# Output block, norm and FP4 block of a two-layer network: work reordered, and one norm's moments computed on ScalarE

## The edit

In `output_and_gelu` the Sqrt table of ScalarE is loaded at the start, the order on ScalarE and VectorE is changed, and the gain is applied by VectorE, with only the bias left on GpSimd. In `feed_forward` the sum and the sum of squared differences of the norm ahead of the FP4 part are taken by ScalarE passes with accumulation, where VectorE took them by its statistics instructions; the scale by 1/6 goes to GpSimd; the last item is settled, and its low part made, by VectorE; the steps at the end are listed in another order.

```diff
 output_and_gelu, ScalarE
-            for t in range(TT):
+            act.activation(root[:, :], ident[:, 0:1], ACT.Sqrt)
+            for t in range(6):
                 heads_high(t)
                 if t >= 1:
                     weights.copy(act, t - 1)
-                if t == TT - 2:
-                    deviation(0)
-            for t in range(half):
-                normalise(t)
-            weights.copy(act, TT - 1)
+            deviation(0)
+            heads_high(6)
+            weights.copy(act, 5)
+            normalise(0)
+            normalise(1)
+            heads_high(7)
+            normalise(2)
+            weights.copy(act, 6)
+            normalise(3)
+            weights.copy(act, 7)
             deviation(1)
             for t in range(half):
+                normalise(half + t)
                 tokens_high(t)
-                normalise(half + t)
 output_and_gelu, VectorE
+            def weigh(t):
+                dve.wait_ge(m.act_ready.sem, m.act_ready.at(t + 1))
+                dve.tensor_tensor(z[:, t, :], z[:, t, :], gamma, ALU.mult).then_inc(m.fo_weighted.sem, 1)
...
+            heads_low(6)
             centre(0)
-            measure(TT - 1)
+            measure(5)
+            heads_low(7)
+            measure(6)
+            weigh(0)
+            weigh(1)
+            measure(7)
+            weigh(2)
+            weigh(3)
             centre(1)
             for t in range(half):
+                weigh(half + t)
                 tokens_low(t)
 output_and_gelu, GpSimd
-                pool.wait_ge(m.act_ready.sem, m.act_ready.at(t + 1))
-                m.pchain.step(pool, pool.tensor_tensor(z[:, t, :], z[:, t, :], gamma, ALU.mult))
+                pool.wait_ge(m.fo_weighted.sem, m.fo_weighted.at(t + 1))
                 pool.tensor_tensor(z[:, t, :], z[:, t, :], beta, ALU.add).then_inc(m.ready.sem, 1)
 feed_forward, TensorE
             turn(pairs + 5)
             last_product(4)
+            turn(pairs + 6)
+            turn(pairs + 7)
+            last_product(5)
             turn_normed(0)
             turn_normed(1)
-            turn(pairs + 6)
-            last_product(5)
             turn_normed(2)
+            last_product(6)
             turn_normed(3)
-            last_product(6)
-            turn(pairs + 7)
-            turn_normed(4)
             last_product(7)
-            for t in range(5, TT):
+            for t in range(4, TT):
                 turn_normed(t)
 feed_forward, ScalarE
+            def in_moments(n):
+                chain = m.achain
+                tiles = (2 * n, 2 * n + 1)
+                act.wait_ge(m.fo_kept.sem, m.fo_kept.at(2 * n + 2))
+                for t in tiles:
+                    ins = act.activation(spread[:, t % 2, :], res[:, t, :], ACT.Identity,
+                                         accum_out=total[:, t:t + 1])
+                chain.step(act, ins)
+                chain.step(act, act.activation(mean[:, span(tiles)], total[:, span(tiles)], ACT.Copy, scale=-1.0 / D))
+                for t in tiles:
+                    ins = act.activation(spread[:, t % 2, :], res[:, t, :], ACT.Square, bias=mean[:, t:t + 1],
+                                         accum_out=square[:, t:t + 1])
+                ins.then_inc(m.variance.sem, 1)
...
+            in_moments(0)
             in_deviation(0)
...
+                if t + 1 == TT - 1:
+                    act.activation(root[:, :], ident[:, 0:1], ACT.Sqrt)
...
             high(items - 2)
+            high(items - 1)
             copy(items - 3)
 feed_forward, VectorE
             def keep(t):
                 dve.wait_ge(m.fo_weighted.sem, m.fo_weighted.at(t + 1))
-                step(dve, dve.tensor_tensor(res[:, t, :], z[:, t, :], res[:, t, :], ALU.add))
-                step(dve, measure(in_norm, t, res[:, t, :]))
-                if t % 2:
-                    steady(in_norm, m.variance, (t - 1, t))
+                dve.tensor_tensor(res[:, t, :], z[:, t, :], res[:, t, :], ALU.add).then_inc(m.fo_kept.sem, 1)
+
+            def in_steady(n):
+                tiles = slice(2 * n, 2 * n + 2)
+                dve.wait_ge(m.variance.sem, m.variance.at(n + 1))
+                dve.tensor_scalar(in_norm.rstd[:, tiles], square[:, tiles], 1.0 / D, EPS, ALU.mult, ALU.add)\
+                   .then_inc(m.evened.sem, 1)
...
-                dve.tensor_scalar(a, a, 1.0 / 6.0, 1e-12, ALU.mult, ALU.max)
+                if n == items - 1:
+                    dve.tensor_scalar(a, a, 1.0 / 6.0, 1e-12, ALU.mult, ALU.max)
...
             first_sum(5)
+            in_steady(1)
             in_centre(1)
             round_up(0)
...
             round_up(items - 1)
+            settle_last()
             last_sum(3)
+            for t in range(4):
+                out_measure(t)
             out_steady((0, 1, 2, 3))
+            low_last()
             last_sum(4)
+            out_measure(4)
             out_centre(1, (0, 1, 2, 3))
 feed_forward, GpSimd, settle(n)
+                a = amax[:, n % slots, 0:count]
+                pool.wait_ge(m.normed.sem, m.normed.at(n + 1))
+                m.pchain.step(pool, pool.tensor_scalar(a, a, 1.0 / 6.0, 1e-12, ALU.mult, ALU.max))
                 pool.wait_ge(m.rounded.sem, m.rounded.at(n + 1))
...
-            for n in range(pairs, items):
+            for n in range(pairs, items - 1):
                 settle(n)
                 low(n)
```

More of the change, by code:

```diff
@@ L150, in __init__ @@
         self.gate_made = signal("gate_made")
+        self.last_settled = signal("last_settled")
+        self.last_low = signal("last_low")
         self.up_made = signal("up_made")
@@ L159, in __init__ @@
         self.fo_kept = signal("fo_kept")
+        self.evened = signal("evened")
         self.down_made = signal("down_made")
@@ L1978, in output_and_gelu @@
         full = sb("gelu_out", [P, 2, BANK], F32)
+        root = sb("so_root", [P, 1], F32)
         product = Product(w, x, [P] * KC, D, None)
@@ L2143, in _ @@
             heads_low(0)
-            for t in range(1, TT):
+            for t in range(1, 6):
                 heads_low(t)
                 measure(t - 1)
+            heads_low(6)
             centre(0)
-            measure(TT - 1)
+            measure(5)
[6 more added lines that the diff above has]
+            weigh(3)
             centre(1)
             for t in range(half):
+                weigh(half + t)
                 tokens_low(t)
@@ L2169, in output_and_gelu @@
     weights.close()
-    for signal in (m.turned, m.high_done, m.low_done, m.products, m.evacuated, m.act_ready, m.ready, m.x_turned,
-                   m.x_high, m.x_low):
+    for signal in (m.turned, m.high_done, m.low_done, m.products, m.evacuated, m.act_ready, m.fo_weighted, m.ready,
+                   m.x_turned, m.x_high, m.x_low):
         signal.close(TT)
@@ L2291, in feed_forward @@
         inv = sb("ffn_inv", [P, FFN_BLOCKS], F32)
+        root = sb("ffn_root", [P, 1], F32)
+        spread = sb("in_spread", [P, 2, D], F32)
+        total = sb("in_total", [P, TT], F32)
+        square = sb("in_square", [P, TT], F32)
+        mean = sb("in_mean", [P, TT], F32)
         class Moments:
@@ L2345, in turn @@
             def turn(n):
-                pe.wait_ge(m.low_done.sem, m.low_done.at(n + 1))
+                if n < items - 1:
+                    pe.wait_ge(m.low_done.sem, m.low_done.at(n + 1))
+                else:
+                    pe.wait_ge(m.last_low.sem, m.last_low.at(1))
                 for part in range(2):
@@ L2458, in fo_normalise @@
                                scale=fo_norm.rstd[:, t:t + 1]).then_inc(m.fo_normed.sem, 1)
+            def in_moments(n):
[11 more added lines that the diff above has]
+                ins.then_inc(m.variance.sem, 1)
             def in_deviation(n):
-                deviation(in_norm, m.variance, m.deviation, n + 1, (2 * n, 2 * n + 1))
+                deviation(in_norm, m.evened, m.deviation, n + 1, (2 * n, 2 * n + 1))
             def normalise(n):
@@ L2477, in high @@
             def high(n):
-                act.wait_ge(m.quantised.sem, m.quantised.at(n + 1))
+                if n < items - 1:
+                    act.wait_ge(m.quantised.sem, m.quantised.at(n + 1))
+                else:
+                    act.wait_ge(m.last_settled.sem, m.last_settled.at(1))
                 if n >= split_slots:
@@ L2529, in _ @@
             turned_weights.copy(act, 4)
+            in_moments(1)
             in_deviation(1)
@@ L2537, in _ @@
             high(0)
+            in_moments(2)
             in_deviation(2)
@@ L2545, in _ @@
             magnitude(2)
+            in_moments(3)
             in_deviation(3)
@@ L2563, in _ @@
             out_normalise(1, (0, 1))
-            high(items - 1)
-            out_high(0)
-            out_high(1)
             copy(items - 2)
             out_normalise(1, (2, 3))
-            out_high(2)
-            out_high(3)
+            copy(items - 1)
+            for t in range(4):
+                out_high(t)
```

(61 more changed lines are left out.)

## What the kernel has to compute

```python
def _self_output(h, residual, w, b, g, be):
    h = h @ w + b
    h = h + residual
    mu = jnp.mean(h, axis=-1, keepdims=True)
    var = jnp.mean(jnp.square(h - mu), axis=-1, keepdims=True)
    return (h - mu) * jax.lax.rsqrt(var + LN_EPS) * g + be
...
    x = _self_output(sa, x, so_w, so_b, so_g, so_be)
    inter = jax.nn.gelu(x @ fi_w + fi_b, approximate=False)
    x = _self_output(inter, x, fo_w, fo_b, fo_g, fo_be)
...
def fp4_quant_dequant(x):          # blocks of 16 along the last dim
    scale = jnp.max(jnp.abs(xb), axis=-1, keepdims=True) / 6.0
    scale = jnp.maximum(scale, jnp.float32(1e-12))
    xn = xb / scale
    idx = jnp.searchsorted(_MID, jnp.abs(xn))
    q = _GRID[idx] * jnp.sign(xn) * scale
...
    gate = fp4_linear(x, w_gate)   # 256 -> 704, both operands quantised
    y = fp4_linear(x, w_up)
    h = jax.nn.silu(gate) * y
    return fp4_linear(h, w_down)   # 704 -> 256
...
x = x + jnp.tanh(g_ffn[0]) * _L0_ffn_ref(_layernorm(x, axis=-1), w_gate, w_up, w_down)
```

## Where the time went without the edit

| what | value |
|---|---|
| median of 3 runs | 1220.58 us (1218.22 to 1221.64) |
| the profiled execution, its own time | 1218.99 us |
| its span in the trace | 1216.8 us |
| busy in the span: TensorE, VectorE, ScalarE, GpSimd | 88%, 70%, 52%, 43% |
| 540 to 555 us: TensorE, VectorE, ScalarE, GpSimd busy | 10.81, 14.14, 8.24, 8.92 us |
| 585 to 600 us: the same | 12.20, 14.48, 7.04, 9.56 us |
| 630 to 645 us: the same | 11.64, 6.98, 9.42, 1.52 us |
| granted TensorE clock in these three, share of full | 0.73, 0.97, 0.87 |

### Profiler output for the unedited kernel

How to read it: one execution, slowest core, us unless ns; L and a number is a source line. 1 busy time by engine, 2 the same in 40 slices (tenths; PEclk the granted TensorE clock), 3 DMA queues, 4 the chain that set the end, 5 groups by cost and what they waited for, 6 DMA issues and landing times. The chain is left out here.

```text
span 1216.8 us, 24180 instructions
## 1 busy us (share of the span) xinstructions
PE 1067.8 (88%) x8434; PEld 607.3 (50%) x8434; DVE 849.4 (70%) x1552; ACT 628.2 (52%) x957; POOL 521.9 (43%) x468
## 2 busy tenths in 40 slices
PE   3889999985789996876768989999879999999995
PEld 1513333333323334463544467777656666666664
DVE  6789999917667744768964589999877556544442
ACT  4218888872146666444454478888632344332321
POOL 7179999200375002324650058874003234343432
PEclk9869999996779998897989999999989999999998
DMA  6542111100621100000003335553010345322223
GB/s 208 195 131 66 47 56 42 42 9 1 185 72 45 45 29 1 1 1 1 2 1 111 132 102 163 174 165 91 2 36 22 92 99 116 73 44 44 44 36 61
DMA packets 55872, 84.75 MB, mean 70 GB/s; under 512 B 10257, under 2 KB 37905, under 8 KB 55505
## 3 DMA queue, kind: packets, MB, share of 16 engines
q1 hardware_dynamic: 43280, 54.36, 14.2%
q0 software_dynamic: 12496, 29.10, 10.4%
HBM read 55.40 MB, written 22.71 MB: 64 GB/s over the span
## 5 line engine op out<-in xcount | busy, mean ns | idle before, releaser
L1580 DVE TENSOR_REDUCE part_max<-psum 128x1 f32<-128x512 f32 x256 | 160.9, 685 | 9.8 <-PE psum L1459 6.6
L1554 ACT ACTIVATE probs<-psum,mask_bias 128x1024 f32<-128x1024 f32 x128 | 141.6, 1113 | 38.6 <-PE psum L1468 38.0
L3099 POOL DMA_INDIRECT sums_dram<-weighted_rows,rows_of x39 | 61.8, 1586 | 154.2 <-DVE weighted_rows L3310 147.2
L1169 DVE TENSOR_REDUCE neg_max<-psum 128x1 f32<-128x512 f32 x128 | 84.3, 689 | 28.4 <-PE psum L1051 24.9
L1459 PE MATMUL psum<-k_stacks,q_stacks 49*128 49x512 f16 x256 | 90.5, 413 | 3.9 <-DVE part_max L1580 2.8
L1468 PE MATMUL psum<-q_stacks,k_stacks 50*128 50x512 f16 x256 | 91.9, 395 | 1.4 <-ACT probs L1554 1.2
L3235 ACT ACTIVATE hidden_hi<-psum 128x640 f16<-128x640 f32 x47 | 33.1, 704 | 114.9 <-PE psum L3153 114.9
L3297 DVE TENSOR_TENSOR prod<-psum,silu 128x682 f32<-128x682 f32 x47 | 40.8, 869 | 65.3 <-ACT silu L3253 64.4
L206 PE MATMUL psum<-experts,slot_x_hi 128*128 x234 | 83.1, 355 | 2.7 <-issue 2.5
L1820 ACT ACTIVATE xt_hi<-psum 128x512 f16<-128x512 f32 x128 | 70.3, 595 | 29.1 <-PE psum L1782 28.9
L1491 PE MATMUL psum<-probs,v_buf 128*32 128x256 f32 x1024 | 82.9, 396 | 1.1 <-ACT probs L1554 0.6
(11 more groups left out here) (497 smaller groups left out, 2969.9 us busy)
## 6 DMA issues: line engine op xcount, KB each, us to landing
z<-in_moe POOLq DMA_DIRECT2D x18, 512.0 KB, 4.2
z<-in_moe SPq DMA_DIRECT2D x9, 512.0 KB, 3.6
k_scr<-k_t_hi SPq DMA_DIRECT2D x16, 256.0 KB, 2.2
v_buf<-values SPq DMA_DIRECT2D x16, 256.0 KB, 2.4
k_buf<-k_scr SPq DMA_DIRECT2D x32, 128.0 KB, 3.1
k_scr<-k_t_lo SPq DMA_DIRECT2D x12, 256.0 KB, 2.4
k_stacks<-k_scr SPq DMA_DIRECT2D x32, 96.0 KB
z<-in_moe POOLq DMA_DIRECT2D x6, 468.0 KB, 4.0
```

The costliest lines, as they stand in the source:

```text
L1169: dve.tensor_reduce(neg_max[:, r % 2, h, t:t + 1], candidate_bank(h), AX.X, ALU.max, negate=True).then_inc(m.maxed.sem, 1)
L1554: act.activation(probs[:, u % 4, :, :], score_banks(u), ACT.Exp, bias=bias, scale=scale).then_inc(m.probs.sem, 1)
L1580: dve.tensor_reduce(part_max[:, r % 2, h, t, c:c + 1], candidate_bank(v, h), AX.X, ALU.max).then_inc(m.maxed.sem, 1)
```

## Measured

Run time went up by 0.72%.

The changed kernel took 1230.76 us (median of 6 runs, 1227.11 to 1232.71) against 1219.4 us before in the same comparison; the ratio is 1.0072 with a 95% interval of 1.0048 to 1.0097. It is slower, by 0.0072 x 1219.4 = 8.8 us (5.9 to 11.8). The profiled execution took 1227.11 us, with a span of 1225.4 us.

A forecast was written before the change was run, and what follows sets the result against it. No single engine was taken to bound the kernel for long between about 462 and 646 us. The terms -1.8 + 3 - 1 - 4.5 = -4.3 us gave 1216.5 us, range 1210.5 to 1222.5.

The forecast's parts named there:

- The end of the block: Tail of the FP4 block: last item settled at 624, turned at 629 us; last product starts about 4.5 us earlier.
- The moments: Norm ahead of the FP4 part: chain per pair grows about 1.7 us the first time; first SiLU 3 us later.
- The output block: Output block: gain on VectorE and first four tiles normalised earlier bring the first GELU product 1.8 us earlier.
- The steady part: FP4 items at 565 to 590 us, paced by VectorE: one small operation moved to GpSimd gives about 1 us.
- its way to the slower side: Norm before FP4: ScalarE accumulation 1 us more per pair, four pairs; tail gains only 1 us: 1224.5 us; slower 0.19.

## Looking back

### Why the prediction was wrong

The forecast was 1216.5 us, faster; measured is 1230.76 us, slower by a ratio of 1.0072 (1.0048 to 1.0097). Two parts of the change cost it, and about equally: the moments of the norm on ScalarE and the new order at the end of the FP4 block. With the moments put back on VectorE alone the ratio fell to 1.0017, with the end of the block put back alone to 1.0029, and with both back to 0.9996. The profile of the changed kernel shows the two as +4.0 us up to the first SiLU and +4.1 us from the last SiLU to the next stage.

**The end of the block: the step that failed.** The prediction said that the last item, settled and split by VectorE, would be turned 8.5 us earlier, so that the last product starts about 4.5 us earlier. The item was turned earlier, its two halves 21.1 and 24.4 us behind the last SiLU against 27.1 us before, but the last product began 32.1 us behind that SiLU against 29.4 us, 2.7 us later, and from the last SiLU to the next stage it took 40.17 us against 36.03 us, 4.1 us more. With this part undone that stretch fell to 35.43 us. The prediction looked at the path of the last item alone, and read its late transpose at 637.56 us as a wait that held the end up. Before, TensorE did other tiles' products and transposes without a gap from 631.76 us to that transpose. Two things made the end longer, and a third took what was left of the gain:
- The new list puts the sixth tile's product behind the last item's transposes, and these wait for a ScalarE copy that stands behind a normalisation waiting for VectorE. Moving this one copy ahead gave back 2.6 us (40.17 to 37.58 us).
- The early load of the Sqrt table, for which the prediction has no term, lies between the last SiLU and a split that TensorE waits for. Leaving it out gave another 1.8 us (to 35.76 us). The Trainium skill ("ScalarE activation tables: per-element evaluation and per-set limits", section "What a function is on this engine") has two functions of different sets one load of 1283 ns apart, and the rows here show 1.28 us.
- With both of these losses away, the low half of the last item was ready 2.7 us earlier than before (19.1 against 21.8 us behind the last SiLU) and the last product began 1.7 us earlier (27.7 against 29.4 us), but the next stage only 0.3 us earlier (35.76 against 36.03 us). The sum behind the last product waited 1.2 us in VectorE's list behind the norm steps of the tile ahead, where it had followed at once. So the new end was worth nothing, rather than 4.5 us.

**The moments: right mechanism, mis-sized.** The prediction put the first SiLU 3 us later, from a chain per pair of tiles that grows by about 1.7 us the first time and is partly paid back. The first SiLU came 4.0 us later, and against the same kernel with the moments on VectorE 44.12 - 39.39 = 4.7 us. At the first pair the size fits: from the end of the sum to the square root of the variance it took 2.5 us in place of 0.9 us, 1.6 us more. At the last pair it took 3.4 us in place of 0.9 us, 2.5 us more. The other 0.9 us are one small VectorE step that took 1.07 us beside a GpSimd pass in place of 0.17 us, in all four profiles that have this pair on ScalarE. And nothing hides the last pair's chain, as the first SiLU stands directly behind it: putting this pair alone back gave 2.6 us. The passes themselves fit the estimate: with their accumulator reads they took 2.3 us (557.55 to 559.82) against an estimated 2.2 us.

**The output block: right in direction, mis-sized.** Forecast was the first GELU product 1.8 us earlier, with the gain applied by VectorE and four tiles normalised earlier. Counted from the block's first transposes it came 0.1 us earlier (24.12 against 24.20 us; in the six other kernels with this part of the change 23.88 to 24.13 us). The reordering itself gave 1.0 us, counted from the first ScalarE pass (22.76 against 23.75 us), and the Sqrt table loaded at the block's start took 0.9 us of it: it delays the first split from 0.45 to 1.36 us behind the transposes, and the prediction has no term for it. That is read from the rows; no run leaves this load out.

**The steady part: not shown.** Forecast was 1 us from taking a small pass off VectorE. From the first to the last SiLU it took 49.89 us against 51.02 us, 1.1 us less, but three profiles with the same code there took 49.17 to 50.56 us, so that a gain of this size isn't told from the spread. No profile shows a cost of GpSimd's added pass. The last two items took 8.0 us each in every profile, as was forecast.

**The sums.** By its own terms, -4.3 us from 1220.58 us, the prediction comes to 1216.3 us and not 1216.5 us, and its way to the slower side, with 4 us for the four pairs on top of the 3 us and an end that gains only 1 us, to 1223.8 us and not 1224.5 us. Neither slip matters beside the error: even that way let the end gain, and it lost 4.1 us. The range, 1210.5 to 1222.5 us, was built around terms whose signs were taken as settled, the end's above all. Between the forecast of -4.3 us and the 8.6 us between the two profiled spans lie 12.9 us: 8.6 us are the end's, 1.0 us the first SiLU's, 1.3 us the output and GELU blocks' (0.5 us gained in place of 1.8 us), 1.1 us the next stage's, and 0.9 us the rest.

**What stays open.** The 1.1 us of the next stage go with its clock: in the changed kernel and three others with the new end the granted clock over its first 10 us was 0.70 to 0.72 and the stage took 56.7 to 56.9 us up to the wide attention, in the kernel before and the two with the old end it was 0.83 and 55.6 us. But a fifth kernel with the new end, the one with the last pair's moments alone back, had 0.87 and 55.2 us, so the new end doesn't always bring it. The 1.5 us behind that stage lie where the code is the same, and the eight profiles differ there by more: from the ranking step of the mixture to the end they took 314.4 to 319.6 us. No run isolates either.

### What to carry to other kernels

Before a step is moved ahead in an in-order list, look at what every engine did in the time that it waited: here the late transpose of one item cost nothing, since other tiles' products filled the time, and the move ahead put its waits in front of them. Work moved from a full engine to an idle one lengthens the chain by its hand-overs, and that is to be priced at the place where nothing else is there to hide it, the last pair and not the first. A table load belongs where its engine waits anyway and nothing waits for it, not merely earlier: both early loads here stood in front of a split that TensorE waited for.

### What the runs showed of the hardware

- A pass of ScalarE with accumulation is two instructions: 0.42 us and then 0.19 us for the accumulator's read (0.51 us and 0.19 us for the squares, with a bias from memory), for 128x256.
- A VectorE pass over 128x2 took 1.07 us in place of 0.17 us beside a GpSimd pass that ended at the same time.
- A table load of ScalarE took 1.28 us at each place, and the pass behind it began within 0.02 us of its end. Left out where TensorE waited for the split behind it, it gave 1.8 us.
- The same code at the same place took 53.1 us with a mean granted clock of 0.90 and 55.9 us with 0.85, in different executions, and a gain of 2.6 us ahead of a stretch was given back down to 0.9 us in it where the clock was 0.79 and not 1.00 (the levels are 2.4 and 1.2 GHz; these are means over the stretch).
